# The causal mask as rows of the score matmuls' operands, two value projections earlier, the second layer norm a step later

### What does this kernel compute?

```python
h = gamma * (relu(win(x) @ W.T + b) - mean) * rsqrt(var + eps) + beta       # (8, 371, 256)
n = layernorm(h)
q, k, v = split(n @ attn_W + attn_b)                                        # 16 heads of 16
scores = where(row <= column, k @ q.T / 4, -10000)                          # causal
h = h + (softmax(scores) @ v) @ out_W + out_b
n = layernorm(h)
w, e = top_k(softmax(n @ gate_w.T), 4)
h = h + sum(w / sum(w) * expert[e](n)) + shared(n)                          # silu(x w1) * (x w3) @ w2
```

### Which lines change?

The mask becomes 26 further rows of the stacks, filled once for both pairs of buffers (`query_marks`, `key_marks`: powers of two whose products are sums that are zero where a key is allowed and very negative where not). The diagonal blocks' matmuls read all 125 rows, the other blocks 96, the second pass 99. GpSimd makes the marks, one DMA moves them to their partitions, and ScalarE copies them into the four stacks at the end of step -2. This replaces six DMAs of ones. Since the three rows of Qs that later hold the maxima now enter the first pass, a DMA sets them to zero in each step before the new queries come in.

`project_v(0)` moves ahead of `transpose_raw(3)`, and `project_v(1)` ahead of the output projection. `ln2_norm` of batch s moves from the end of step s to heads 0 to 2 of step s + 1, and what reads it (`transpose_n2`, `gate_logits`) goes one head later.

```diff
+FIVE = 5
+MARKS = -(-128 // FIVE)
+MROWS = XROWS + MARKS
+QUERY_MARKS = [2.0 ** (72 - 26 * i) for i in range(FIVE)]
+KEY_MARKS = [-2.0 ** (26 * i - 52) for i in range(FIVE)]
...
-            Qs.append(sbe(f"Qs{p}", [XROWS, H, TP], BF16))
-            Ks.append(sbe(f"Ks{p}", [XROWS, H, TP], BF16))
+            Qs.append(sbe(f"Qs{p}", [MROWS, H, TP], BF16))
+            Ks.append(sbe(f"Ks{p}", [MROWS, H, TP], BF16))
...
                         wait_apart(sp, qk_stored[half], 16 * (f + 1))
+                        if X:
+                            sp.dma_start(Qs[p][SROWS:XROWS, half * HH:(half + 1) * HH, :],
+                                         padding[0:PARTS, 0:TP // 2].bitcast(BF16).unsqueeze(1).to_broadcast([PARTS, HH, TP])
+                                         ).then_inc(stack_in[half], 16)
...
                     if h % HH == 0:
-                        pe.wait_ge(stack_in[h // HH], 16 * LOADS * (m + 1))
+                        pe.wait_ge(stack_in[h // HH], stacked(m))
+                    if h == 0 and m < 2:
+                        pe.wait_ge(marks_ready, 2 * (m + 1))
                     q, k = Qs[m % 2], Ks[m % 2]
                     wait(pe, mxa_done, H * m + h)
-                    pe.matmul(mx[:, 0, 256:T], ident_bf[:], mask_bf[:, 0, 0:T - 256], start=True, stop=False, skip_group_check=True)
-                    pe.matmul(mx[:, 0, 0:T], q[0:SROWS, h, 256:TP], k[0:SROWS, h, 0:T], start=False, stop=True,
-                              skip_group_check=True).then_inc(mxa_ready, 1)
+                    pe.matmul(mx[:, 0, 0:256], q[0:SROWS, h, 256:TP], k[0:SROWS, h, 0:256], start=True, stop=True)
+                    pe.matmul(mx[:, 0, 256:T], q[:, h, 256:TP], k[:, h, 256:T], start=True, stop=True).then_inc(mxa_ready, 1)
                     wait(pe, mxb_done, H * m + h)
-                    pe.matmul(mx[:, 1, :].rearrange("p (a c) -> p a c", a=2)[:, :, 0:128], ident_bf[:], mask_bf[:], start=True, stop=False, skip_group_check=True)
-                    pe.matmul(mx[:, 1, 0:128], q[0:SROWS, h, 0:128], k[0:SROWS, h, 0:128], start=False, stop=False, skip_group_check=True)
-                    pe.matmul(mx[:, 1, 128:384], q[0:SROWS, h, 128:256], k[0:SROWS, h, 0:256], start=False, stop=True,
-                              skip_group_check=True).then_inc(mxb_ready, 1)
+                    pe.matmul(mx[:, 1, 0:128], q[:, h, 0:128], k[:, h, 0:128], start=True, stop=True)
+                    pe.matmul(mx[:, 1, 128:256], q[0:SROWS, h, 128:256], k[0:SROWS, h, 0:128], start=True, stop=True)
+                    pe.matmul(mx[:, 1, 256:384], q[:, h, 128:256], k[:, h, 128:256], start=True, stop=True).then_inc(mxb_ready, 1)
...
-                    if R and 2 <= h < 2 + KC:
-                        transpose_n2(s, p, h - 2)
+                    if R and 3 <= h < 3 + KC:
+                        transpose_n2(s, p, h - 3)
...
-                    if R and h == 5:
+                    if R and h == 6:
                         gate_logits(s)
...
                     weigh_values(3)
+                if F:
+                    project_v(0)
                 if beside:
                     slot(AFTER_HEADS + 1)
                 if X:
                     transpose_raw(3)
-                if F:
-                    project_v(0)
...
                     transpose_o(1)
+                if F:
+                    project_v(1)
                 if X:
                     for t in range(NT):
                         if beside:
                             slot(AFTER_HEADS + 4 + t)
                         project_out(t)
                 if F:
-                    project_v(1)
...
-                    act.wait_ge(route_const, 3)
-                    act.wait_ge(pads_ready, 3)
-                    for stack in Ks:
-                        for i in range(SROWS, XROWS):
-                            act.dma_start(stack[i:i + 1, :, :].rearrange("p h (c n) -> p (h c) n", n=128),
-                                          ones_bf[0:H * NT, :]).then_inc(ones_in, 16)
...
                     values(1)
                     values(2)
+                if F and not M:
+                    act.wait_ge(marks_in, 16)
+                    for b in range(2):
+                        for i, stack in enumerate((Qs[b], Ks[b])):
+                            nc.scalar.activation(stack[SROWS:MROWS].rearrange("p h (c n) -> p (h c) n", n=128),
+                                                 marks[SROWS:MROWS, i, :].unsqueeze(1).to_broadcast([PARTS + MARKS, H * NT, 128]),
+                                                 ACT.Copy).then_inc(marks_ready, 1)
...
+                    if R and h == 7:
+                        route_logits(s, p)
                     if X and M:
                         maxima(m, h)
                     elif M and h >= FIRST_MAXIMA:
                         maxima(m, h - FIRST_MAXIMA)
-                    if R and h == 6:
-                        route_logits(s, p)
+                    if R and h < NT:
+                        ln2_norm(s - 1, h)
...
                 if X:
-                    for t in range(NT):
-                        ln2_norm(t)
+                    if s == B - 1:
+                        for t in range(NT):
+                            ln2_norm(s, t)
```

More of the change, by code:

```diff
@@ L29 @@
 XROWS = SROWS + PARTS
+FIVE = 5
+MARKS = -(-128 // FIVE)
+MROWS = XROWS + MARKS
+assert MROWS <= 128
+QUERY_MARKS = [2.0 ** (72 - 26 * i) for i in range(FIVE)]
+KEY_MARKS = [-2.0 ** (26 * i - 52) for i in range(FIVE)]
 E, HID, TOPK = 16, 128, 4
@@ L62 @@
 EPS = 1e-5
-NEG = -1.0e30
 ROUTE_OPS = 13
@@ L78 @@
 AX = mybir.AxisListType
-WORK = ([("tb", 0, "T"), ("mt", 1, "E"), ("tb", 1, "T"), ("conv", 0, "F"), ("rt", 0, "R"), ("conv", 1, "F"), ("rt", 1, "R"), ("tb", 2, "T"),
-         ("conv", 2, "F"), ("onorm", 0, "E"), ("lg", 0, "R")] + [("n1t", t, "F") for t in range(NT)]
+WORK = ([("tb", 0, "T"), ("mt", 1, "E"), ("tb", 1, "T"), ("conv", 0, "F"), ("conv", 1, "F"), ("rt", 0, "R"), ("tb", 2, "T"),
+         ("conv", 2, "F"), ("rt", 1, "R"), ("onorm", 0, "E"), ("lg", 0, "R")] + [("n1t", t, "F") for t in range(NT)]
         + [("onorm", 1, "E"), ("qk", 0, "F"), ("mt", 0, "M"), ("qk", 1, "F"), ("rk", 0, "R"), ("onorm", 2, "E"), ("qk", 2, "F"), ("qk", 3, "F"),
-           ("onorm", 3, "E"), ("v", 0, "F"), ("ot", 0, "E"), ("ot", 1, "E")] + [("out", t, "E") for t in range(NT)] + [("v", 1, "F"), ("v", 2, "F")])
+           ("v", 0, "F"), ("onorm", 3, "E"), ("ot", 0, "E"), ("ot", 1, "E"), ("v", 1, "F")] + [("out", t, "E") for t in range(NT)] + [("v", 2, "F")])
 FIRST_WORK = ([("conv", t, "F") for t in range(NT)] + [("n1t", t, "F") for t in range(NT)] + [("qk", u, "F") for u in range(3)]
@@ L159, in build @@
         ident_bf = sb("ident_bf", [128, 128], BF16)
-        mask_bf = sb("mask_bf", [128, 2, 128], BF16)
+        marks = sb("marks", [128, 2, 128], BF16)
         iota_e = sb("iota_e", [128, E])
@@ L273, in build @@
         const_in, vec_in, pool_const, prep = sem("const_in"), sem("vec_in"), sem("pool_const"), sem("prep")
-        v_const, fold_ready, bias_ready, convw_in, pads_ready, var_in, deviation_ready, scale_ready, ones_in = sem("v_const"), sem("fold_ready"), sem("bias_ready"), sem("convw_in"), sem("pads_ready"), sem("var_in"), sem("deviation_ready"), sem("scale_ready"), sem("ones_in")
+        v_const, fold_ready, bias_ready, convw_in, pads_ready, var_in, deviation_ready, scale_ready = sem("v_const"), sem("fold_ready"), sem("bias_ready"), sem("convw_in"), sem("pads_ready"), sem("var_in"), sem("deviation_ready"), sem("scale_ready")
+        marks_made, marks_in, marks_ready = sem("marks_made"), sem("marks_in"), sem("marks_ready")
         dve_const, x_in = sem("dve_const"), sem("x_in")
@@ L327, in out_parts, with stacked @@
             return sum(16 * (2 if ROWS[m % NT] % 16 else 1) for m in range(n % SUMMED, n, SUMMED))
+        def stacked(b):
+            return 16 * (LOADS * (b + 1) + max(0, b - 1))
         def plan(s, name, k):
@@ L431, in step @@
                         wait_apart(sp, parts_ready, 4 * f + 2 * half + 2)
-                        wait_apart(sp, stack_in[half], 16 * LOADS * f)
+                        wait_apart(sp, stack_in[half], stacked(f - 1))
                         sp.dma_start(qk_scratch[half].rearrange("q a p t -> p q a t"),
@@ L456, in store_rows @@
                     sp.dma_start(expert_rows[row:row + 128, 0:D], n2s[b % 2][:, t, 0:D]).then_inc(shared_sent[b % 2], 16)
+            sp.wait_ge(marks_made, 2 * FIVE + 4)
+            sp.dma_start(marks[SROWS:MROWS], marks[0:PARTS + MARKS]).then_inc(marks_in, 16)
             sp.wait_ge(pad_const, 5)
@@ L514, in _ @@
             pe.wait_ge(convw_in, 16)
-            pe.wait_ge(pool_const, 4)
+            pe.wait_ge(pool_const, 2)
             pe.wait_ge(deviation_ready, 1)
@@ L595, in exp_scores @@
                         pe.wait_ge(nmax_in[h // HH], 16 * PARTS * (s + 1))
-                    if h == 0:
-                        pe.wait_ge(ones_in, 16 * 2 * PARTS)
```

(51 more changed lines are left out.)

### What does the profiler show before the change?

How to read it: one execution, slowest core, us unless ns; L and a number is a source line. 1 busy time by engine, 2 the same in 40 slices (tenths; PEclk the granted TensorE clock), 3 DMA queues, 4 the chain that set the end, 5 groups by cost and what they waited for, 6 DMA issues and landing times.

```text
span 710.7 us, 14796 instructions
## 1 busy us (share of the span) xinstructions
PE 590.7 (83%) x4416; PEld 441.9 (62%) x4416; DVE 483.1 (68%) x1712; ACT 335.0 (47%) x837; POOL 414.1 (58%) x643
## 2 busy tenths in 40 slices
PE   5957999998999989889889779998999999999000
PEld 4633655755656656557545458787889999998000
DVE  3456775786776867867867555476766777777495
ACT  1301454463463453543646255457566777776000
POOL 5330354534875956848938365546677666666474
PEclk9867999999999999999999999999999999999555
DMA  5263505717348156265189423335596555552795
GB/s 167 71 145 78 132 13 134 194 46 165 93 106 179 58 123 155 63 144 131 54 173 336 140 92 87 113 93 180 178 299 180 168 162 147 171 169 67 271 412 197
DMA packets 65503, 104.54 MB, mean 147 GB/s; under 512 B 13544, under 2 KB 52407, under 8 KB 65041
## 3 DMA queue, kind: packets, MB, share of 16 engines
q1 hardware_dynamic: 48673, 73.96, 39.0%
q0 software_dynamic: 11840, 24.98, 10.2%
q10 hardware_dynamic: 4912, 4.65, 2.0%
HBM read 60.21 MB, written 44.95 MB: 148 GB/s over the span
## 4 chain that ended last, share of the span: by engine, by line
PE 42%; POOL 14%; DVE 13%; issue 5%; ACT 3%; DMA 1%; ACTq 0%; SPq 0%; POOLq 0%; DVEq 0%
PE ex L838 13%; PE pv L846 7%; PE work L818 4%; POOL expert_rows L1520 4%; PE pv L615 4%; POOL total L1618 3%; PE mx L838 3%; PE work L651 2%; POOL P L1531 2%; DVE nmax L1176 2%; POOL rstd L1553 1%; DVE nmax L1179 1%; POOL hcur L1540 1%; PE work L631 1%; POOL resid L1548 1%
## 5 line engine op out<-in xcount | busy, mean ns | idle before, releaser
L1604 POOL DMA_INDIRECT results<-scaled,place_i x108 | 105.4, 976 | 59.9 <-issue 41.7
L1520 POOL DMA_INDIRECT expert_rows<-n,row_i x96 | 101.8, 1060 | 20.5 <-issue 18.7
L838 PE MATMUL ex<-rowsT,w_now 128*128 128x128 f32 x816 | 108.7, 276 | 3.0 <-ACT rowsT L1021 1.2
L838 PEld LDWEIGHTS ex<-rowsT,w_now 128*128 128x128 f32 x816 | 99.2, 192 | 5.8 <-issue 4.1
L1531 POOL TENSOR_SCALAR_AFFINE_SELECT P<-P 128x256 f32<-128x256 f32 x128 | 52.8, 412 | 63.0 <-ACT P L899 61.7
L1176 DVE TENSOR_REDUCE nmax<-mx 128x1 f32<-128x371 f32 x128 | 68.8, 538 | 21.2 <-PE mx L585 20.4
L846 PE MATMUL pv<-w,hidden 128*128 (+1 forms) x264 | 79.8, 384 | 2.4 <-DVE scaled L1417 1.5
L1021 ACT ACTIVATE rowsT<-work 128x256 f32<-128x256 f32 x132 | 50.6, 384 | 48.0 <-PE work L818 47.5
L897 ACT ACTIVATE P<-ex 128x371 f32<-128x371 f32 x128 | 60.8, 475 | 26.1 <-PE ex L600 24.5
L1038 ACT ACTIVATE w_now<-w 128x512 f32 x108 | 67.4, 624 | 7.2 <-PE ex L838 5.3
L1384 DVE TENSOR_TENSOR hidden<-silu,ex 128x128 f32<-128x128 f32 x108 | 31.1, 288 | 44.7 <-ACT silu L1050 44.6
(11 more groups left out here) (210 smaller groups left out, 1330.4 us busy)
## 6 DMA issues: line engine op xcount, KB each, us to landing
rows<-expert_rows SPq DMA_DIRECT2D x108, 134.5 KB, 2.2
yc<-results SPq DMA_DIRECT2D x24, 512.0 KB, 10.9
qk_scratch<-qkp SPq DMA_DIRECT2D x16, 576.0 KB, 3.9
Qs<-qk_scratch SPq DMA_DIRECT2D x96, 96.0 KB, 3.2
w<-w_in SPq DMA_DIRECT2D x3, 2176.0 KB
Ks<-qk_scratch SPq DMA_DIRECT2D x16, 288.0 KB, 5.0
Ks<-qk_scratch SPq DMA_DIRECT2D x16, 192.0 KB, 5.4
expert_rows<-n SPq DMA_DIRECT2D x24, 128.0 KB, 4.4
```

The lines of the kernel that those rows point to most:

```text
L838: mm = pe.matmul(hid_place(j)[:, units], w, rowsT[:, j % 2, 128 * c:128 * (c + 1)], start=(c == 0), stop=(c == KC - 1))
L1520: nc.gpsimd.indirect_dma_start(out=expert_rows, out_offset=bass.IndirectOffsetOnAxis(ap=row_i[0:ROWS[t], n:n + 1], axis=0), in_=n2[0:ROWS[ ...
L1604: nc.gpsimd.indirect_dma_start(out=results, out_offset=bass.IndirectOffsetOnAxis(ap=place_i[:, u:u + 1], axis=0), in_=scaled[:, u, :], in_ ...
```

### How fast was the old version?

| What | Value |
|---|---|
| median of 3 runs | 714.73 us (714.16 to 716.32) |
| profiled execution, its span | 712.47 us, 710.7 us |
| TensorE matmul busy | 590.7 us (83%) |
| VectorE, GpSimd, ScalarE busy | 483.1, 414.1, 335.0 us |
| chain that ended last, by engine | PE 42%; POOL 14%; DVE 13%; issue 5%; ACT 3% |
| ScalarE copy of 128x256 f32 (L1021) | 384 ns each |
| ScalarE copy of 128x512 f32 (L1038) | 624 ns each |
| VectorE reduction of 128x371 (L1176) | 538 ns each |

### Faster or slower?

Run time went up by 1.0%.

The changed kernel took 721.27 us in the median (719.04 to 725.05, 4 runs) against 715.09 us before (714.16 to 716.32, 4 runs): the ratio on record is 1.0103, with a 95% interval of 1.0073 to 1.0133 (the two medians alone stand at 1.0086 to each other, inside that interval). It is about 1% slower.

What follows compares the result with a forecast made beforehand. Seven attention steps were taken as bound by a chain of waits through TensorE, VectorE and GpSimd. A gain of 7 us less 3.5 us at the start gave 3.5 to 4 us: 711.0 us, range 704.5 to 716.5 us.

Steps and rivals of the forecast that it cites:

- the mask costs no matmul any more: Maxima pass on TensorE: 115 and 256 columns go, pipelined starts give about 0.16 us a head, 0.5 us a step.
- The step's end chain: From output projection to first maxima: normalisation leaves the chain, values' projections move; net gain 0.3 to 0.7 us a step.
- the normalisation's move: VectorE at the step's end: takes out about 1.06 us, puts two 0.42 us passes back between maxima, leaving some 0.6 us.
- the projections that fill TensorE's waits: Values' projections, about 0.86 us each, fill idle 0.94 and 0.67 us; output some 0.3 us later, 0.9 us behind it goes.
- The size of a step's gain: Attention steps of about 49.6 us: together about 1 us gained in each of seven, 7 us in all.
- the order's 0.3 to 0.7 us: Step's end: net gain a step from moving the normalisation and the values' projections.
- the mask's 0.5 us: Five or six late heads: pipelined starts shorten the TensorE-VectorE turns, 0.5 us a step; GpSimd's stretch hides the rest.
- The start: Before the first attention: ScalarE's four fills delay first maxima and its copy; 4 to 6 us lost, 1 to 2 back.
- ScalarE's fills: Start: four blocks of 6,144 elements a partition, about 5.9 us each, 23.6 us together against 17.83 us idle; costs 4 to 6 us.
- cheaper maxima at the low clock: Start: the maxima, cheaper at the low clock, give 1 to 2 us back of the 4 to 6 us lost.

### Why was the prediction wrong?

The forecast was 711.0 us, a gain of about 4 us, and the measured time is 721.27 us, a loss of about 6.

**The main cause: TensorE's clock.** The change takes 371 columns a head off TensorE and moves work away from the place where TensorE waits for VectorE, behind the output projection (0.88 us for the second head's scores, 0.69 us before). Its granted clock then drops to the lower of its two levels, 1.2 GHz, in parts of every step. In the five steps behind the first output projection the clock was 1.00 before and 0.90 to 0.96 after, and they took 254.45 us in place of 246.52. That the clock is the cause and not a trace of a longer chain was shown by adding work: with 14 dead matmuls a step (their results are read by nothing) in places where TensorE waits anyway, and nothing else altered, the clock stayed at 1.00, the five steps took 242.02 us, and the changed kernel ran in 710.73 us against 713.69 us of the kernel before beside it (ratio 0.9956, interval 0.9937 to 0.9974). So in the profiled executions the lower clock cost at least 12.4 us of five steps, and the change without it gains 4.5 us there.

The Trainium skill says on its page "TensorE: Matmul & The Clock Gate", section "Part 1: The HAM clock gate": "the default state is throttled, and activity releases the throttle." The trace agrees: behind 2 us in which TensorE was busy for 0.91 us the changed kernel's clock was at 0.51, and with TensorE busy throughout it came back within the 4 us that followed.

**The step that failed** was "the mask costs no matmul any more", counted as a saving of 0.16 us a head, 0.5 us a step, and nothing else. The columns did go. But the forecast reckoned with no change of the clock, which stood at 1.00 in the five steps of the kernel before, and did not ask what kept it there. Leaving the mask's matmuls out of the kernel before, with nothing in their place, gave 712.93 against 713.23 us (ratio 1.0002): steps of 48.83 us at the full clock, against 49.6 us before, and steps of 50.16 us where the clock was 0.93. So the columns that the mask cost were part of what kept the clock up. They were not all of it: with the new order alone, and the mask's columns in place, the clock fell as well (about 14 us of the five steps).

**The step's end chain** was forecast to gain 0.3 to 0.7 us a step by the normalisation's move and by the projections that fill TensorE's waits. At the full clock this came true: with the order alone two of the five steps ran at 1.00, and each took 48.95 us against 49.6 us, a gain of 0.6 us. From the first residual to the first maxima it is 4.64 us in place of 5.66, the 1.0 us that was forecast; at the third head's maxima, behind two of the normalisation's passes, 0.6 us of this is left (7.61 against 8.17 us), as forecast. That number held by luck: 1.06 us less two passes of 0.42 us is 0.2 us, but before the change VectorE had waited 0.28 us for the third head's scores, and the second pass now fills such a wait.

But the gain of the order alone over the whole kernel (711.39 against 713.23 us, ratio 0.9978, interval 0.9957 to 0.9998) did not come from there. Its five steps together lost 2.3 us, with 14 us at the lower clock, and its last two steps gained 5.0 us (94.90 against 99.93 us), which was not forecast. A projection moved ahead of the output is also work taken from behind it, where TensorE waits for VectorE. That this brings the falls there is argued and not shown by itself, but the places fit: four of the changed kernel's eight falls come 6 to 8 us behind an output projection, and with the order alone two of three; with the rows alone, in the old order, one of four.

**The size of a step's gain** was put at about 1 us in each of seven steps, as a sum of the order's 0.3 to 0.7 us and the mask's 0.5 us. The two do not add up. At the full clock the step took 48.84 us with the mask's matmuls left out, 48.95 us with the order alone, and with both, in the run with the dead matmuls, 48.7 to 48.9 us in four of the five steps: 0.7 to 0.9 us less than the 49.6 us before, hardly more than either alone. What holds the step there was not looked into. The first of the five gained 1.4 us (46.77 against 48.21 us). The last two steps together gained nothing in the full change (99.91 against 99.93 us).

**The start** was put at a net loss of 3.5 us: 4 to 6 us for ScalarE's fills, which would push the first maxima to 44 us and ScalarE's copy to 55.5 us, less 1 to 2 us for cheaper maxima at the low clock. The fills took 5.3 us each, not 5.9, and began at 30.31 us where the forecast began them at 32, so the maxima came at 40.99 us and the copy at 51.29 us. The first attention scores came at 77.14 us against 77.03 us before, so nearly nothing was lost by then. Both terms are there, but of other sizes: with the mask's columns put back as dead matmuls beside the fills these scores came at 80.25 us. In these single executions, then, the fills cost 3.2 us and the missing columns gave 3.1 us back. The 1.1 us by which the first output was late came behind that, in a step with 3.4 us at the lower clock (none before); with the dead matmuls in TensorE's waits the first output came at 119.32 us, 0.3 us earlier than before. The Trainium skill, page "ScalarE: Activation LUTs", section "What ACT_TABLE_LOAD costs", gives 186 ns and 0.833 ns an element; an estimate from that page is 5.30 us for 6,144 elements. The trace agrees (5.30 to 5.32 us).

**Neither half alone.** The mask as rows alone, in the old order, cost 0.35% (715.57 against 713.23 us), the order alone gained 0.2%; together they lose 1%. Each alone has 14 to 20 us at the lower clock in the five steps, and both together have 40.8 us. A good part of the difference lies in the last two steps, where both together lack the 5 us that the order alone gains. That the two halves thin out TensorE's work in the same step is the reading that fits the clock; it was not taken apart further. The last two steps stay open.

### What carries over to other kernels?

A matmul that looks like waste can be what holds TensorE's clock at its upper level: before taking work off an engine that waits often, look at the granted clock beside its busy time in windows of 1 or 2 us, and ask which pauses the saving will lengthen or leave with less work around them. If a change of order or a saving makes all engines' chains shorter and the kernel slower, compare the granted clock of the same stretch first. A cheap test tells cause from trace: put dead matmuls (their results are read by nothing) into the waits, and see whether more work takes less time. Where they stand matters more than how many they are: 14 a step in the waits kept the clock at 1.00, while 32 a step spread over all heads left three falls in five steps.

### What did the runs show of the hardware?

The clock fell without a long pause. In front of the fall at 227 us in the changed kernel TensorE's longest idle time was 0.88 us; short pauses close together came before it. In front of the fall at head 7, at 244.3 us, the longest in 8 us was even shorter, 0.35 us, and TensorE counts as busy for 1.65 of the last 2 us. Most of that was a row of twelve matmuls of 16 columns each:

```profile
241.97 1.46 PE L571 MATMUL work<-gate,n2T 128*128 128x16 f32 x12
```

In the kernel before, 2 us with TensorE busy for 1.04 us (from 241.6 us on) and pauses of 0.69 us passed at the full clock. So neither the longest pause nor the busy time alone told where the clock would fall. The Trainium skill knows a case of short pauses, in a matmul kernel that cycles through PSUM banks, on its page "TensorE: Matmul & The Clock Gate", section "A second HAM failure mode: psum-queue depth-cycling": there the engine "micro-idles between MM groups frequently enough that HAM oscillates" (HAM is the monitor that sets the clock). The trace agrees, though here the pauses are waits for VectorE (0.88 and 0.35 us).

Where it falls changes from step to step in one execution of the same program: with the mask's matmuls left out, two of four steps ran at 1.00 throughout (48.83 us) and two at 0.93 in the mean (50.16 us).

A microsecond at the lower clock did not cost half a microsecond: 40.8 us of it cost 12.4 us in the five steps, 0.30 us each. The price depends on the place. With the mask as rows alone, a step with 3.4 us at the lower clock took 48.98 us and one with none 48.97 us; with the order alone, 3.4 us made 50.58 us of 48.95. That part of it lies where GpSimd or VectorE holds the step would explain this; it was not tested.
